# A six-layer local-attention block: V made in its own slot, two blocked V buffers, one rotated q/k buffer, GpSimd's occasional work ahead of the Newton step

## What was changed

V of tile s is computed in slot s instead of slot s+1, and evacuated in slot s. `Vs` has one buffer instead of two, so an evacuation waits for the store of the tile before. `Vw` has two buffers instead of one, with a semaphore `placed` for each. The store of V(g) waits for the V product of tile g-2, not g-1, and the loads of blocks for the scores of tile g, not g+1. `rotA` has one buffer instead of two, so VectorE's products wait for the transposes of the tile before. On GpSimd the low parts of weights are made in halves, in slots 4, 5, 8, 9, 12, 13 of a layer instead of whole in slots 7, 11, 15, and they, the low part of x and the tables stand ahead of the Newton step instead of behind it. The weight loads of a layer move by a slot to fit.

```diff
...
         sq = sb("sq", [P, 2 * HALF])
-        rotA = sb("rotA", [P, 2, 2, 2 * HALF])
+        rotA = sb("rotA", [P, 2, 2 * HALF])
         rotB = sb("rotB", [P, 2, 2 * HALF])
...
         kT = sb("kT", [P, PAIRS, 3 * P])
-        Vs = sb("Vs", [P, 2, INNER])
-        Vw = sb("Vw", [P, NW, HALF])
+        Vs = sb("Vs", [P, INNER])
+        Vw = sb("Vw", [P, 2, NW, HALF])
         prob = sb("prob", [P, 2, HEADS, 2 * WIN])
...
         x_rows = kT[:].rearrange("p a n -> p (a n)")[:, 0:TOK].rearrange("p (c i f) -> p c i f", c=CHUNKS, i=4)
-        centred = Vw[:]
-        normed = rotA[:, 0].rearrange("p a (b n) -> p (a b) n", b=2)
-        phiQ = rotA[:, 1].rearrange("p a (b n) -> p (a b) n", b=2)
+        centred = Vw[:, 0]
+        normed = rotA[:].rearrange("p a (b n) -> p (a b) n", b=2)
+        phiQ = Vw[:, 1]
         ysb = normed
...
             sem, ["nsq_done", "ln_done", "guess_done", "newton", "rinv_done"])
-        s_done, mn_done, sub_done, expA_done, expB_done, sum_done, rs_done, pt_done, pt_evac, placed = map(
+        s_done, mn_done, sub_done, expA_done, expB_done, sum_done, rs_done, pt_done, pt_evac = map(
             sem, ["s_done", "mn_done", "sub_done", "expA_done", "expB_done", "sum_done", "rs_done", "pt_done",
-                  "pt_evac", "placed"])
+                  "pt_evac"])
+        placed = sem2("placed")
         v_done, v_evac, v_kept, av_done, on_done, ot_done, o_evac, y_done, xmid_done = map(
...
                 sp.wait_ge(v_evac, g + 1)
-                if g:
-                    sp.wait_ge(av_done, g)
+                if g >= 2:
+                    sp.wait_ge(av_done, g - 1)
                 else:
                     sp.wait_ge(l4_out, 3 * CHUNKS)
-                sp.dma_start(v_keep[(t + 1) * P:(t + 2) * P], Vs[:, g % 2]).then_inc(v_kept, 16)
+                sp.dma_start(v_keep[(t + 1) * P:(t + 2) * P], Vs[:]).then_inc(v_kept, 16)
                 sp.wait_ge(v_kept, 16 * (g + 2))
-                sp.wait_ge(s_done, min(g + 2, NT))
+                sp.wait_ge(s_done, g + 1)
                 for r in range(2):
...
                                    [[INNER, 2 * WIN], [WIN * INNER, NW], [1, HALF]])
-                    sp.dma_start(Vw[64 * r:64 * r + 64], rows).then_inc(placed, 16)
+                    sp.dma_start(Vw[64 * r:64 * r + 64, g % 2], rows).then_inc(placed[g % 2], 16)
...
             sp.dma_start(v_keep[P - WIN:P], Wv6[0, 0:WIN]).then_inc(v_kept, 16)
-            sp.wait_ge(wlo_done, 2)
+            sp.wait_ge(wlo_done, 4)
             o_weights(0)
...
                 if more and t == 2:
-                    sp.wait_ge(wlo_done, 3 * l + 3)
+                    sp.wait_ge(wlo_done, 6 * l + 6)
                     qk_weights(l + 1, 0)
...
                     scale_rows(l + 1)
-                if more and t == 6:
-                    sp.wait_ge(wlo_done, 3 * l + 4)
+                if more and t == 5:
+                    sp.wait_ge(wlo_done, 6 * l + 8)
                     qk_weights(l + 1, 1)
-                if more and t == 10:
-                    sp.wait_ge(wlo_done, 3 * l + 5)
+                if more and t == 9:
+                    sp.wait_ge(wlo_done, 6 * l + 10)
                     v_weights(l + 1)
-                if l and t == 5:
+                if l and t == 6:
                     sp.wait_ge(a_done, NB * CHUNKS * l)
...
                     ffn_in_weights(l)
-                if l and t == 6:
+                if l and t == 7:
                     sp.wait_ge(f_done, CHUNKS * l)
...
-            def weights_low(l, i):
+            def weights_low(l, i, h):
...
                 w = wqk[:, l % 2, i] if i < 2 else wv[:, l % 2]
-                gp.tensor_tensor(w[:, 1, :], raw(l, i), w[:, 0, :].bitcast(F32), ALU.subtract).then_inc(wlo_done, 1)
+                at = slice(h * HALF, h * HALF + HALF)
+                gp.tensor_tensor(w[:, 1, at], raw(l, i)[:, at], w[:, 0, at].bitcast(F32), ALU.subtract).then_inc(wlo_done, 1)
             def add(g, h):
...
                 pool.wait_ge(prod_done[h], g + 1)
-                gp.tensor_tensor(rotA[:, g % 2, h, :], rotA[:, g % 2, h, :], rotB[:, h, :], ALU.add).then_inc(add_done[h], 1)
+                gp.tensor_tensor(rotA[:, h, :], rotA[:, h, :], rotB[:, h, :], ALU.add).then_inc(add_done[h], 1)
...
                 pool.wait_ge(add_done[h], g + 1)
-                qk = rotA[:, g % 2, h, :].rearrange("p (a d) -> p a d", d=HD)
+                qk = rotA[:, h, :].rearrange("p (a d) -> p a d", d=HD)
                 gp.tensor_tensor(qk, qk, rinv[:, h, :].unsqueeze(2).broadcast_to([P, HEADS, HD]),
...
             def slot(s):
                 k, c = s % 4, s // 4
+                l, u = s // TILES, s % TILES
                 if s < NT:
...
                     scale(s, 1)
+                if s + 1 < NT:
+                    add(s + 1, 0)
                 if k == 1 and c + 1 < NC:
                     x_low(c + 1)
-                if s + 1 < NT:
-                    add(s + 1, 0)
-                    newton_step(s + 1)
-                l, u = s // TILES, s % TILES
-                if l + 1 < DEPTH and u in (7, 11, 15):
-                    weights_low(l + 1, u // 4 - 1)
+                if l + 1 < DEPTH and 4 <= u < 14 and u % 4 < 2:
+                    weights_low(l + 1, u // 4 - 1, u % 4)
                 if s >= TILES - 5 and (s - (TILES - 5)) % TILES < TPB and (s - (TILES - 5)) // TILES + 1 < DEPTH:
                     table((s - (TILES - 5)) // TILES + 1, (s - (TILES - 5)) % TILES)
+                if s + 1 < NT:
+                    newton_step(s + 1)
...
                 gp.tensor_tensor(phiK[:, c % 2], relu_k[:, c % 2], min_k[:, c % 2], ALU.add).then_inc(la_phik, 1)
-            weights_low(0, 0)
-            weights_low(0, 1)
+            weights_low(0, 0, 0)
+            weights_low(0, 0, 1)
+            weights_low(0, 1, 0)
+            weights_low(0, 1, 1)
             ln4(1)
...
                 table(0, j)
-            weights_low(0, 2)
+            weights_low(0, 2, 0)
+            weights_low(0, 2, 1)
             ln4(2)
...
             def evac_v(g):
                 act.wait_ge(v_done, g + 1)
-                if g >= 2:
-                    act.wait_ge(v_kept, 16 * g)
-                ac.activation(Vs[:, g % 2], ps[:, 4:6, :].rearrange("p a n -> p (a n)"), ACT.Copy).then_inc(v_evac, 1)
+                if g:
+                    act.wait_ge(v_kept, 16 * (g + 1))
+                ac.activation(Vs[:], ps[:, 4:6, :].rearrange("p a n -> p (a n)"), ACT.Copy).then_inc(v_evac, 1)
...
                     exp_rest(s - 2)
-                if 0 <= s - 1 < NT:
-                    evac_v(s - 1)
+                if s < NT:
+                    evac_v(s)
                 if s < NT:
...
                 l, u = s // TILES, s % TILES
-                if l + 1 < DEPTH and u in (6, 10, 14):
-                    weights_high(l + 1, (u - 6) // 4)
+                if l + 1 < DEPTH and u in (4, 8, 12):
+                    weights_high(l + 1, u // 4 - 1)
...
             def products(g, h):
                 dve.wait_ge(sq_done[h], g + 1)
-                if g >= 2:
-                    dve.wait_ge(t_done[h], g - 1)
                 if g:
+                    dve.wait_ge(t_done[h], g)
                     dve.wait_ge(add_done[h], g)
...
                 qk = ps[:, 0:2, :].rearrange("p a (h d) -> p a h d", d=HD)
-                ve.tensor_tensor(rotA[:, g % 2, h, :].rearrange("p (a h d) -> p a h d", a=2, d=HD), qk,
+                ve.tensor_tensor(rotA[:, h, :].rearrange("p (a h d) -> p a h d", a=2, d=HD), qk,
                                  tab[:, 0, :].rearrange("p (a d) -> p a d", a=2).unsqueeze(2).broadcast_to([P, 2, 8, HD]),
             def qk(g, h):
...
                 if g % TILES == 0:
-                    pe.wait_ge(wlo_done, 3 * l + h + 1)
+                    pe.wait_ge(wlo_done, 6 * l + 2 * h + 2)
                 if h == 0 and g % TPC == 0:
...
                     for i in range(4):
-                        ins = tr(ps[:, 4 + a, i * P:(i + 1) * P], rotA[:, g % 2, h, a * HALF + i * P:a * HALF + (i + 1) * P])
+                        ins = tr(ps[:, 4 + a, i * P:(i + 1) * P], rotA[:, h, a * HALF + i * P:a * HALF + (i + 1) * P])
                 ins.then_inc(t_done[h], 1)
             def v(g):
...
                 if g % TILES == 0:
-                    pe.wait_ge(wlo_done, 3 * l + 3)
-                pe.wait_ge(t_evac[1], g + 1)
+                    pe.wait_ge(wlo_done, 6 * l + 6)
+                if g:
+                    pe.wait_ge(t_evac[1], g)
                 for h in range(2):
...
             def prob_transposes(g):
-                pe.wait_ge(v_evac, min(g + 2, NT))
+                pe.wait_ge(v_evac, min(g + 3, NT))
                 pe.wait_ge(expB_done, g + 1)
...
             def av(g):
                 pe.wait_ge(pt_evac, g + 1)
-                pe.wait_ge(placed, PLACED * (g + 1))
+                pe.wait_ge(placed[g % 2], PLACED * (g // 2 + 1))
                 for m in range(PAIRS):
...
```

(6 more changed lines are left out.)

## The computation

```python
for i in range(6):
    x = attn_layer(shift_tokens(x), Wqkv[i], q_scale[i], k_scale[i], Wo[i]) + x
    x = ffn_layer(shift_tokens(x), ln_g[i], ln_b[i], W1[i], b1[i], W2[i], b2[i]) + x

def attn_layer(x, Wqkv, qs, ksc, Wo):
    q, k, v = split_heads(x @ Wqkv)               # 128 -> 3 * 1024
    q, k = l2norm(q) * qs, l2norm(k) * ksc
    q = q * cos * scale + rotate_half(q) * sin * scale
    k = k * cos / scale + rotate_half(k) * sin / scale
    sim = q @ k2.T * 8                            # 32 queries, 64 keys of two windows, masked
    out = softmax(sim) @ v2
    return merge_heads(out) @ Wo
```

## The kernel as it stood

| what | value |
|---|---|
| median of 3 runs | 1915.12 us (1909.03 to 1919.72) |
| the profiled execution: its time, its span | 1918.23 us, 1916.4 us |
| TensorE busy (matmul) | 1674.8 us, 87% |
| VectorE, ScalarE, GpSimd busy | 1325.7, 1135.4, 1055.6 us |
| mean granted TensorE clock | 0.95 of full speed |
| bytes moved by DMA | 183.66 MB, 96 GB/s |

### Its profile

The page is one execution under the profiler, slowest core; times in us unless marked ns, Lnnn a source line. Parts: engine busy times, 40 slices in busy tenths (PEclk is TensorE's granted clock), DMA queues, the critical chain, the costliest instruction groups (busy, mean ns, idle before and its releaser), DMA issues.

```text
span 1916.4 us, 74333 instructions
## 1 busy us (share of the span) xinstructions
PE 1674.8 (87%) x33124; PEld 1324.2 (69%) x33124; DVE 1325.7 (69%) x1586; ACT 1135.4 (59%) x2212; POOL 1055.6 (55%) x899
## 2 busy tenths in 40 slices
PE   6658889989889999988899989899898888999976
PEld 5346677777677777767677777777677776777753
DVE  3646667767767777767777767777777767777732
ACT  3235566665666665665665665665666655666642
POOL 3245566566566565555665564664665665665510
PEclk8778899999999999999999999999999999999998
DMA  3003444343344343353443443442453433343340
GB/s 109 34 11 77 106 123 109 86 108 90 94 123 105 101 109 96 89 132 85 109 99 87 108 119 89 113 106 79 104 126 94 120 86 91 90 113 94 87 111 22
DMA packets 95438, 183.66 MB, mean 96 GB/s; under 512 B 10024, under 2 KB 29440, under 8 KB 95104
## 3 DMA queue, kind: packets, MB, share of 16 engines
q1 hardware_dynamic: 95120, 178.91, 36.6%
HBM read 126.45 MB, written 52.56 MB: 93 GB/s over the span
## 4 chain that ended last, share of the span: by engine, by line
PE 49%; DMA 15%; issue 12%; ACT 9%; POOL 8%; DVE 6%; SPq 1%; POOLq 0%; DVEq 0%; ACTq 0%
PE ps L818 36%; DMA Vw<-v_keep 13%; PE ps L821 12%; ACT sq L434 3%; DVE rotB L684 2%; POOL rotA L327 2%; POOL rotA L346 2%; DVE nrm L690 2%; ACT prob L461 2%; ACT gl L514 1%; POOL wqk L310 1%; DMA v_keep<-Vs 1%; ACT L509 1%; SPq L235 1%; POOL ln_r L351 1%
## 5 line engine op out<-in xcount | busy, mean ns | idle before, releaser
L327 POOL TENSOR_TENSOR rotA<-rotA,rotB 128x1024 f32<-128x1024 f32 x192 | 455.6, 2373 | 310.6 <-DVE rotB L684 310.5
L818 PE MATMUL ps<-wqk,x_hl 128*128 128x512 f32 x1152 | 358.2, 449 | 18.7 <-DVE rotB L684 16.2
L346 POOL TENSOR_TENSOR rotA<-rotA,rinv 128x1024 f32<-128x1024 f32 x192 | 365.4, 1903 | 9.8
L690 DVE TENSOR_REDUCE nrm<-sq 128x16 f32<-128x1024 f32 x192 | 233.1, 1214 | 164.4 <-ACT sq L434 164.4
L680 DVE TENSOR_TENSOR rotA<-ps,rot_tab 128x1024 f32<-128x1024 f32 x192 | 234.5, 1221 | 124.7 <-ACT sq L434 124.4
L434 ACT ACTIVATE sq<-ps 128x1024 f32<-128x1024 f32 x192 | 196.9, 1026 | 199.7 <-PE ps L818 199.4
L450 ACT ACTIVATE qT<-ps 128x512 f32<-128x512 f32 x192 | 114.7, 598 | 305.2 <-PE ps L821 305.2
L818 PEld LDWEIGHTS ps<-wqk,x_hl 128*128 128x128 f32 x1152 | 222.8, 203 | 96.9 <-issue 40.2
L821 PE MATMUL ps<-mats,rotA 128*128 128x128 f32 x1552 | 226.6, 292 | 31.5 <-ACT kT L451 15.7
L818 PE MATMUL ps<-Vw,PT 64*32 64x64 f32 x12288 | 152.4, 231 | 94.4 <-DMA Vw<-v_keep 47.3
L821 PEld LDWEIGHTS ps<-mats,rotA 128*128 128x128 f32 x1552 | 187.7, 150 | 66.6 <-issue 30.6
(11 more groups left out here) (124 smaller groups left out, 2422.8 us busy)
## 6 DMA issues: line engine op xcount, KB each, us to landing
Vw<-v_keep SPq DMA_DIRECT2D x192, 512.0 KB, 6.7
v_keep<-Vs SPq DMA_DIRECT2D x96, 512.0 KB, 3.2
rot_tab<-in_c_rot SPq DMA_DIRECT2D x48, 128.0 KB, 6.4
w_raw<-in_c_wqk SPq DMA_DIRECT2D x11, 512.0 KB, 7.5
wo<-in_c_wo SPq DMA_DIRECT2D x6, 512.0 KB, 7.2
w_raw<-in_c_wv SPq DMA_DIRECT2D x5, 512.0 KB, 7.2
w<-in_c_w SPq DMA_DIRECT2D x6, 342.0 KB
kT<-in_L_attn_x SPq DMA_DIRECT2D x4, 256.0 KB, 4.3
```

The source lines that it names most:

```text
L327: gp.tensor_tensor(rotA[:, g % 2, h, :], rotA[:, g % 2, h, :], rotB[:, h, :], ALU.add).then_inc(add_done[h], 1)
L346: gp.tensor_tensor(qk, qk, rinv[:, h, :].unsqueeze(2).broadcast_to([P, HEADS, HD]), ALU.mult).then_inc(scaled[h], 1)
L690: ve.tensor_reduce(nrm[:, h, :], sq[:].rearrange("p (a d) -> p a d", d=HD), AX.X, ALU.add).then_inc(nrm_done[h], 1)
L818: return te.matmul(o, lhsT, rhs, start=start, stop=stop, **kw)
```

## Timing with the edit

Run time went down by 4.7%.

The changed kernel took 1826.05 us (median of 4 runs, 1819.36 to 1835.87), the kernel before 1917.42 us in the same comparison (4 runs). The ratio is 0.9533, with a 95% interval of 0.9478 to 0.9588: 91 us less. Timed once more beside later experiments it took 1829.42 us against 1915.0 us, ratio 0.9546 (0.9505 to 0.9586), 86 us less.

What follows compares the result with a forecast made beforehand. The prediction took TensorE to bound the layers, so only its idle time could be won: 79 - 16 - 3 - 5 = 55 us less, giving 1862 us, range 1835 to 1896.

Steps and rivals of the forecast that it cites:

- two waits of TensorE: For the blocks of V, 47.3 us in 45 slots, and the layer norm's power on GpSimd, 31.7 us in 16 waits.
- weight parts made whole right ahead of the slot with the power: On GpSimd, three whole weight low parts in each of five layers were said to explain about 15 of 16 power waits.
- the sum: TensorE's idle time won back: 79 - 16 - 3 - 5 = 55 us less, no work being added.
- the idle time given back: Of 79.0 us of TensorE waits, 16 us, 3 us and 5 us were counted as not won.
- A third of the load's wait: Where the gelu holds ScalarE, TensorE would wait longer for k's evacuation instead, giving 16 us back.
- The power's rest: TensorE's wait for the layer norm's power on GpSimd would keep 3 us of its 31.7 us.
- the single rotated buffer: One buffer for rotated q and k adds some 5 us, in slots where other matmuls stand before the transposes.
- The other side: V's evacuation waits for the previous store, slack 0.9 us; ScalarE's 1 us delay in some 70 slots: near 1930 us; slower 0.07.

## Looking back

### Why the prediction was right in direction and too small

**The main cause.** The blocks of V are now loaded a slot ahead of their use. With only that undone, so that each load again started behind the scores and was wanted in the next slot, the changed kernel went from 1829.4 us to 1904.7 us, against 1910.0 us for the kernel before beside it. That is 75 to 82 us of a gain of 86 to 91 us. With GpSimd's old order alone put back it took 1842.1 us, so that order is worth 13 to 22 us in the changed kernel. With both undone it took 1917.2 us, so the early load alone brought 75 us there too. GpSimd's new order given to the kernel before alone brought nothing that can be told (ratio 0.9984, interval 0.9952 to 1.0016).

**Right: which waits go.** The prediction read two waits of TensorE as the target, 47.3 us for the load and 31.7 us for the layer norm's power on GpSimd. After the change the first is 0 and the second 3.3 us. It put nearly all of the second down to weight parts made whole right ahead of the slot with the power; with them put back there, and the rest of GpSimd's old order, the wait was 30.3 us in 17 cases.

**Wrong: the sum held idle time only.** "What the change can win is therefore TensorE's own idle time" was the step that failed. The sum was 55 us of idle time and nothing for matmuls. The profiled execution of the changed kernel is 82.3 us shorter: 63.3 us of idle time and 19.0 us less busy time for the same 33124 matmuls. In a second profile it is 89.2 us, 67.8 and 21.4. So 19 to 21 us of the miss is a term that the sum didn't have, and 8 to 13 us is idle time that it had given up for lost. Between the first and last scores alone the busy time fell by 32.1 us (1529.5 to 1497.5 us), of which 13.0 us came back outside.

The cause lies in the granted clock. The kernel before has places like this one (its timeline, idle before in brackets):

```profile
1056.63 0.65 PE L821 MATMUL ps<-mats,ln_r 128*128 128x128 f32 x4
1057.12 1.04 PE L821 MATMUL ps<-mats,rotA 128*128 128x128 f32 x8
1058.64 1.13 PE L818 MATMUL ps<-Vw,PT 64*32 64x64 f32 x92 [0.49 <-DMA Vw<-v_keep]
1061.11 0.75 PE L818 MATMUL ps<-Vw,PT 64*32 64x64 f32 x36 [1.34 <-issue]
1061.79 1.97 PE L821 MATMUL ps<-mats,rotA 128*128 128x128 f32 x8
1063.41 2.29 PE L818 MATMUL ps<-wqk,x_hl 128*128 128x512 f32 x6
```

and its windows for two stretches, one where TensorE had run without a gap and the one behind these gaps:

```profile
1041.00:1044.00 3.00, 3.00 (x141) 2.59 (x140) 2.07 (x3) 2.00 (x3) 0.08 (x1) 1.00 0.00 0
...
1061.79:1063.40 1.61, 1.61 (x9) 1.61 (x9) 1.22 (x1) 0.00 (x0) 1.13 (x1) 0.50 0.43 163
```

At 0.50, the level of 1.2 GHz, eight transposes took 1.97 us; in the first stretch, at 1.00, 2.4 GHz, eight took 1.03. The Trainium skill's page "TensorE: Matmul & The Clock Gate", section "What's actually happening", has these two rates in its table; the trace agrees, with 0.50 and 1.00 in stretches that lie within one level. Behind the first slots such a batch of eight transposes of rotated q or k took over 1.5 us in 18 of 180 cases in the kernel before and in 3 of 183 in the changed one. It was 9 of 179 with only the load late again and 17 of 181 with GpSimd's old order too.

The mean granted clock over the timed runs beside each other was 0.950 before and 0.964 after. If the rest is time at half the clock, that is 10.0% of 1915 us and 7.2% of 1829 us, so 60 us less of it, and half of that, an estimate of 30 us, is what matmuls at the full rate save. The 19 to 21 us measured as busy time lie below it, as the mean also counts time in which TensorE stands. The clock moved with the load: it was 0.953 with only the load late again, against 0.964, and 0.949 with GpSimd's old order too, against 0.962 with that order and the early load. But in the profiles of these two pairs the early load took 50 to 55 us of idle time away and only 8 to 10 us of busy time. So some 10 of the 19 to 21 us come with the load, and for the rest no single part of the change was found. That the gaps lower the clock is read from these traces together; no run changed the clock alone.

**Mis-sized: the idle time given back.** The prediction took 24 us off the 79.0 us of the two waits. The idle time fell by 63.3 and 67.8 us in the two profiles, so 11 to 16 us didn't come back. The terms came out otherwise than forecast. A third of the load's wait, 16 us, was to go into the wait for the evacuated k; that wait rose by 4.0 us (5.3 in the second profile). In the slots with the gelu the mechanism holds: with the load late there again, that wait fell by 6.7 us for 8.2 us of load wait. But it acts in one slot of four. The power's rest was put at 3 us and is 3.3. The wait for the scaled q and k, which the single rotated buffer may have a part in, rose by 3.1 us where 5 us were given, and the wait for VectorE's gated product rose by 5.1 us, which was not foreseen.

**Wrong: each wait was priced by its length in the list.** The prediction took 31 us for the load and 29 us for the power. The early load was worth 75 to 82 us and GpSimd's order 13 to 22 us. Two things are shown. The waits stand in line in the same slot: with the power in time and the load late TensorE waited 62.0 us for the load instead of 47.3. This moves time from one line of the list to the other and leaves their sum as it is, so it doesn't explain the larger gain in all. And idle time that no semaphore explains ("issue" in the list) moved too: from 70.8 us with only the load late to 59.6 and 53.1 us in the two profiles of the changed kernel, and from 70.5 to 41.7 us in the two kernels with GpSimd's old order. When the power's wait went from the kernel with the early load, 27.0 us of it, "issue" rose from 41.7 us to those 59.6 and 53.1 us, so less than the wait was gained.

**The other side didn't come.** The prediction's strongest way to a slower kernel was that V's evacuation would wait for the store of the tile before, at a slack of 0.9 us. It does wait, in 17 of 95 tiles, 9.8 us in all and 0.9 us at the longest, and TensorE's list of waits has no line for the evacuation of V.

**Open.** How the 75 us split between the wait itself (58.1 us in one profile), slower matmuls and "issue" idle time is known from single profiles only, whose times lie up to 11 us from the medians. GpSimd's order gave 12 us between the two kernels with V in its own slot and the late load (1917.2 and 1904.7 us), about what the two waits together lost (70.4 to 60.8 us). In the kernel before it gave 3 us (1910.0 and 1907.1 us), though the two waits lost 14.3 us; why was not followed up. Whether the single rotated buffer costs the 5 us that the prediction gave it was not run alone.

### What to carry to other kernels

A wait of the engine that sets the pace costs its own length and what the engine does more slowly after it. Here the whole change took 63 to 68 us of idle time and 19 to 21 us of matmul time with it, and the early load alone 50 to 55 us and 8 to 10 us, so look at the granted clock behind the gaps before pricing their removal. Where two late arrivals stand ahead of each other in one slot, the list of waits charges the second only with what the first left over: 41.7 us for the load with the power late, 58.1 us with it in time. Expect less than its line of the first one alone; here it gave 3 and 12 us for 29 and 26 us of wait. A load that is issued in the same slot position but wanted one slot later costs a buffer and no bandwidth.

### What the runs showed of the hardware

TensorE stands still for reasons that no semaphore shows, and mostly at a set distance behind a load. In the kernel before there are 38 such stops over 0.3 us behind the first slots, 60.9 us together, and 30 of them end 8 to 14 us after a load of blocks (two halves of 512 KB) began to be issued; in the changed kernel 35 of 48 do. That alone says little, as all work of a slot stands at a set distance from the load. The changed kernel still has 58.3 us of them (52.1 in its second profile), but with only the load late they were 69.5 us. Moving one load in four to the middle of a slot, with another one late, moved them: stops in the scores rose from 10.8 to 23.7 us, with single ones of 3.9 to 4.4 us, and in the slots that had no load at their head any more all such stops fell from 14.1 to 6.7 us. The page shows that instructions come by DMA too; these lines are the same in the kernel before and in the changed one:

```profile
q8 instruction: 262, 4.29, 1.0%
q14 instruction: 56, 0.46, 0.1%
```

4.29 MB in 262 packets is 16.4 KB each. The Trainium skill's page "Runtime: NRT & Kernel Launch", section "Instruction fetch mechanics", says that an engine's instructions are fetched in blocks of 16 KiB, 256 instructions, which agrees with the packets. The products with V and the scores use up about 256 TensorE instructions (128 matmuls with 128 weight loads) in some 1.5 us. That the stops are such fetches held up behind a load of 1 MB is a possible reading; it was argued from the times and not tested alone.
